# Attention and mixture block on 8 cores: key/value weights joined between the two turns of x, and the deviation applied to the keys behind their rotation

## The diff under test

It has two parts. TensorE no longer turns both halves of x first, each with a filler product behind it: it turns the first half, joins the weights of keys and values, turns the second half, and issues one filler. ScalarE copies in the same order: first half of `x_t`, joined weights, second half. The products for keys and values wait for the half of `x_t` that they read, no longer for both at their start. The second part is on VectorE: the multiply of the key table by `rstd1` is gone, the keys are rotated with the plain table into `rk_plain`, and one more multiply behind the rotation scales them by `rstd1` into `rk`.

```diff
--- before.py
+++ after.py
@@ -144,11 +144,12 @@
         ve1 = sb("ve1", [P, KT])
         rstd1 = sb("rstd1", [P, KT])
         x_t = sb("x_t", [P, S])
-        rope_k = sb("rope_k", [P, KT, 1, 2 * D])
+        rope_k = tab[:, TAB_K:TAB_Q].rearrange("p (t o c) -> p t o c", t=KT, o=1)
         rope_q = sb("rope_q", [P, KT, 1, 2 * D])
         rot_ka, rot_kb = sb("rot_ka", [P, KT, G, D]), sb("rot_kb", [P, KT, G, D])
         rot_qa, rot_qb = sb("rot_qa", [P, 2, KT, HG, D]), sb("rot_qb", [P, 2, KT, HG, D])
         rk = sb("rk", [P, KT * G, D])
+        rk_plain = sb("rk_plain", [P, KT, G * D])
         rq = sb("rq", [P, QT * H, D])
         rest_k = sb("rest_k", [P, KT * G, D])
         rest_q = sb("rest_q", [P, QT * H, D])
@@ -258,6 +259,7 @@
         xt_full, xt_done = sem("xt_full"), sem("xt_done")
         kv_full, q_full = sem("kv_full"), sem("q_full")
         rope_scaled, rot_k, rot_q, rk_done, rq_done = (sem(n) for n in ("rope_scaled", "rot_k", "rot_q", "rk_done", "rq_done"))
+        rk_turned = sem("rk_turned")
         k_high, rest_k_done, k_mid, k_low, k_repeated = (sem(n) for n in ("k_high", "rest_k_done", "k_mid", "k_low", "k_repeated"))
         q_high, rest_q_done, q_mid, q_low = (sem(n) for n in ("q_high", "rest_q_done", "q_mid", "q_low"))
         q_repeated = [sem("q_repeated0"), sem("q_repeated1")]
@@ -411,12 +413,15 @@
 
             act.wait_ge(wa_in, 16)
             nc.scalar.activation(wa_scaled[:, :], wa[:, 0:P], ACT.Copy, scale=-1.0 / E, accum_out=wa_less[:, :]).then_inc(wa_summed, 1)
-            for half in range(2):
+            def copy_turned(half):
+
                 act.wait_ge(xt_full, half + 1)
                 nc.scalar.activation(x_t[:, 2 * half * P:2 * (half + 1) * P], bank(half)[:, 0:2 * P], ACT.Copy).then_inc(xt_done, 1)
 
+            copy_turned(0)
             act.wait_ge(wkv_full, 1)
             nc.scalar.activation(wqkv[:, P:P + 2 * G * D], bank(6)[:, 0:2 * G * D], ACT.Copy).then_inc(wkv_done, 1)
+            copy_turned(1)
             act.wait_ge(wq_full, 1)
             nc.scalar.activation(wqkv[:, 0:P], bank(7)[:, 0:P], ACT.Copy).then_inc(wq_done, 1)
 
@@ -589,10 +594,6 @@
             last.then_inc(parts_padded, 1)
 
 
-            dve.wait_ge(rstd1_done, 1)
-            nc.vector.tensor_tensor(rope_k[:, :, 0, :], tab[:, TAB_K:TAB_Q].rearrange("p (t c) -> p t c", t=KT),
-                                    rstd1[:, :].rearrange("p (t o) -> p t o", o=1).to_broadcast([P, KT, 2 * D]), ALU.mult)\
-              .then_inc(rope_scaled, 1)
             def scale_query_table():
                 dve.wait_ge(rep_full, 1)
                 nc.vector.tensor_tensor(rope_q[:, :, 0, :].rearrange("p (t e) c -> p t e c", e=2),
@@ -668,17 +669,21 @@
                 dve.wait_ge(k_full, 1)
                 nc.vector.tensor_copy(k_t[:, 0, keys], bank(K_BANK).bitcast(BF16)[:, keys]).then_inc(k_copied, 1)
 
-            dve.wait_ge(rope_scaled, 1)
             dve.wait_ge(kv_full, 1)
             by_cos(k_src, rope_k, rot_ka[:, :, :, :])
             by_sin(k_src, rope_k, rot_kb[:, :, :, :], 0)
             by_sin(k_src, rope_k, rot_kb[:, :, :, :], 1).then_inc(rot_k, 1)
             dve.wait_ge(rot_k, 1)
-            nc.vector.tensor_tensor(rk[:, :, :], rot_ka[:, :, :, :].rearrange("p t h d -> p (t h) d"),
-                                    rot_kb[:, :, :, :].rearrange("p t h d -> p (t h) d"), ALU.add).then_inc(rk_done, 1)
+            nc.vector.tensor_tensor(rk_plain[:, :, :], rot_ka[:, :, :, :].rearrange("p t h d -> p t (h d)"),
+                                    rot_kb[:, :, :, :].rearrange("p t h d -> p t (h d)"), ALU.add).then_inc(rk_turned, 1)
+            dve.wait_ge(rk_turned, 1)
+            dve.wait_ge(rstd1_done, 1)
+            nc.vector.tensor_tensor(rk[:, :, :].rearrange("p (t h) d -> p t (h d)", t=KT), rk_plain[:, :, :],
+                                    rstd1[:, :].rearrange("p (t o) -> p t o", o=1).to_broadcast([P, KT, G * D]), ALU.mult)\
+              .then_inc(rk_done, 1)
             scale_query_table()
             key_high()
-            dve.wait_ge(rope_scaled, 2)
+            dve.wait_ge(rope_scaled, 1)
             dve.wait_ge(q_full, 1)
             by_cos(q_src[0], rope_q, rot_qa[:, 0, :, :, :])
             key_rest()
@@ -1071,24 +1076,28 @@
 
             keep_warm(8, HEAD_WARM)
             pe.wait_ge(ident_done, 1)
-            for half in range(2):
+
+            def turn(half):
+
                 pe.wait_ge(x_in[half], 16)
                 for i in range(2):
                     last = nc.tensor.transpose(bank(half)[:, i * P:(i + 1) * P], x_sb[:, 2 * half + i, :], ident_f[:, :])
                 last.then_inc(xt_full, 1)
-                keep_warm(1, HEAD_WARM)
+
             def join_weights(rows_of, cols, out, ready):
 
                 nc.tensor.matmul(out[:, 0:cols], wa[rows_of, 0:P], wa[rows_of, P:P + cols], start=True, stop=False)
                 nc.tensor.matmul(out[:, 0:cols], wa_less[rows_of, 0:1].to_broadcast([rows_of.stop - rows_of.start, P]),
                                  wa[rows_of, P:P + cols], start=False, stop=True).then_inc(ready, 1)
 
+            turn(0)
             pe.wait_ge(wa_summed, 1)
             join_weights(slice(QL, QL + KVL), 2 * G * D, bank(6), wkv_full)
+            turn(1)
             keep_warm(1, HEAD_WARM)
-            pe.wait_ge(xt_done, 2)
             pe.wait_ge(wkv_done, 1)
             for t in range(KT):
+                pe.wait_ge(xt_done, t // 2 + 1)
                 last = nc.tensor.matmul(kv_ps[:, t, :], x_t[:, t * P:(t + 1) * P], wqkv[:, P:P + 2 * G * D], start=True, stop=True)
             last.then_inc(kv_full, 1)
             join_weights(slice(0, QL), P, bank(7), wq_full)
```

## What the kernel has to compute

```python
def reference(x, Wqa, Wqb, Wkva, Wkvb, Wout, bout, wi, bi, wo, bo, lora_A, lora_B, gate_w, gate_b):
    # x: (4, 512, 128) f32; H = 16 query heads, KVH = 4 key/value heads, D = 8
    xn = (x - x.mean(-1)) / sqrt(x.var(-1) + 1e-5)        # layernorm without weights
    q = (xn @ Wqa @ Wqb).reshape(b, s, H, D)
    kv = (xn @ Wkva @ Wkvb).reshape(b, s, KVH, D, 2)
    k, v = kv[..., 0], kv[..., 1]
    q, k = _rope(q), _rope(k)      # pairs (x1, x2) -> (x1*cos - x2*sin, x1*sin + x2*cos)
    k, v = repeat(k, 4), repeat(v, 4)                     # over heads
    w = softmax(causal(einsum('bqhd,bkhd->bhqk', q, k) * D ** -0.5))
    x = x + einsum('bhqk,bkhd->bqhd', w, v).reshape(b, s, E) @ Wout + bout
    # then a layernorm and a top-2 mixture of 8 low-rank experts (d_ff 512), added to x
    return x + ffn(layernorm(x))
```

## The kernel as it stood

| what | value |
|---|---|
| time, median of 3 runs | 50.41 us (49.74 to 51.32) |
| time of the profiled execution | 50.54 us |
| span in that execution, slowest core (core 4) | 48.7 us |
| spans of the eight cores | 47.1 to 48.7 us |
| busy: PE, DVE, ACT, POOL | 89%, 61%, 54%, 34% |
| filler products in the chain after the first and second turn (L1069) | 0.43 us from 4.94, 0.43 us from 5.79 |

### Profiler output for the unedited kernel

One profiled execution on the slowest core, in us unless ns is written; L12 is line 12 of the kernel. 1 busy time (PEld: TensorE's weight loads), 2 busy tenths in 40 slices (PEclk: granted clock), 3 DMA queues, 4 the chain that ended last, 5 costly groups with the idle time before them and its releaser, 6 DMA issues.

```text
span 48.7 us, 1517 instructions; the slowest of 8 cores (47.1 to 48.7 us)
## 1 busy us (share of the span) xinstructions
PE 43.2 (89%) x592; PEld 28.8 (59%) x594; DVE 29.6 (61%) x102; ACT 26.3 (54%) x61; POOL 16.7 (34%) x65
## 2 busy tenths in 40 slices
PE   3999999987998968989999999999799699999900
PEld 1334368853525825556776778885646468889700
DVE  2205820859919999898979754404095896549130
ACT  0913520235289643997978997953356724940000
POOL 3989599100083467136552742400014000000000
DMA  0381066994000000000000000000000000000012
GB/s 0 49 278 63 0 7 19 161 426 201 0 0 0 0 0 20 0 7 0 13 0 0 0 13 0 0 20 0 0 0 0 0 0 0 0 13 0 0 34 74
DMA packets 1128, 1.71 MB, mean 35 GB/s; under 512 B 128, under 2 KB 992, under 8 KB 1120
## 3 DMA queue, kind: packets, MB, share of 16 engines
q1 hardware_dynamic: 720, 1.32, 12.2%
q10 hardware_dynamic: 400, 0.28, 2.0%
HBM read 1.47 MB, written 0.13 MB: 33 GB/s over the span
## 4 chain that ended last, share of the span: by engine, by line
PE 77%; ACT 10%; DVE 3%; issue 3%; DVEq 1%
PE ps L1069 16%; PE ps L1041 11%; PE ps L1217 7%; PE ps L919 5%; PE ps L1007 5%; PE ps L1209 4%; PE ps L984 4%; PE ps L1224 3%; PE ps L1062 2%; PE ps L1092 2%; PE ps L1077 2%; PE ps L1082 2%; ACT probs L486 2%; ACT v_aug L478 2%; ACT q_max_t L464 2%
## 5 line engine op out<-in xcount | busy, mean ns | idle before, releaser
L705 DVE TENSOR_REDUCE neg_max<-ps 128x2 f32<-128x512 f32 (+3 forms) x16 | 12.2, 818 | 1.8 <-PE ps L991 1.8
L1069 PE MATMUL ps<-const-bfloat16-1.0 128*128 128x512 bf16 x30 | 10.7, 464 | 1.0 <-PEq L1295 0.8
L486 ACT ACTIVATE probs<-ps 128x1024 f32<-128x1024 f32 (+1 forms) x12 | 10.3, 885 | 0.7 <-PE ps L1015 0.6
L1041 PE MATMUL ps<-probs,v_aug 128*32 128x64 f32 (+2 forms) x256 | 5.9, 235 | 0.0
L1069 PEld LDWEIGHTS ps<-const-bfloat16-1.0 128*128 128x128 bf16 x32 | 3.4, 115 | 3.5 <-issue 2.4
L1041 PEld LDWEIGHTS ps<-probs,v_aug 128*32 128x32 f32 x256 | 4.7, 109 | 1.0 <-issue 0.3
L984 PE MATMUL ps<-k_t,q_t 64*128 64x256 bf16 (+3 forms) x32 | 4.2, 301 | 0.3 <-ACT probs L486 0.2
L919 PE MATMUL ps<-ident_b,q_parts 128*128 128x128 bf16 x32 | 3.8, 222 | 0.6 <-ACT q_t L456 0.4
L1007 PE MATMUL ps<-q_max_t,k_t 64*128 64x128 bf16 (+1 forms) x72 | 4.0, 224 | 0.0
L314 POOL TENSOR_TENSOR rstd<-ve,neg_half 128x4 f32<-128x4 f32 (+1 forms) x2 | 1.8, 919 | 5.9 <-DVE ve L817 5.4
L1217 PE MATMUL ps<-u_t,wbig 128*128 128x256 f32 x16 | 3.8, 381 | 0.0
(11 more groups left out here) (153 smaller groups left out, 80.7 us busy)
## 6 DMA issues: line engine op xcount, KB each, us to landing
wbig<-w_big SPq DMA_DIRECT2D x1, 902.0 KB, 7.1
x_sb<-x SPq DMA_DIRECT2D x2, 128.0 KB, 3.5
tab<-tables ACTq DMA_DIRECT2D x1, 112.5 KB, 3.6
wa<-w_a ACTq DMA_DIRECT2D x1, 96.0 KB, 3.6
row_sb<-rows SPq DMA_DIRECT2D x1, 68.0 KB, 5.2
y<-y_sb SPq DMA_DIRECT2D x1, 64.0 KB, 1.6
y<-y_sb ACTq DMA_DIRECT2D x1, 64.0 KB, 1.6
```

The costliest lines, as they stand in the source:

```text
L486: nc.scalar.activation(probs[:, g, :, UNIT_PLACES[u], :], score_banks(("exp", g, u))[:, :, 0:n].rearrange("p i (s c) -> p i s c", c=P), AC ...
L705: last = nc.vector.tensor_reduce(neg_max[:, g, block, :], score_banks(("max", g, u))[:, :, at:at + (block + 1) * P], AX.X, ALU.max, negate ...
L1041: last = nc.tensor.matmul(pv_ps[32 * h:32 * h + 32, :].rearrange("p (t q) -> p t q", q=HALF) [:, first:last_block + 1:step, :], v_aug[:, j ...
L1069: nc.tensor.matmul(bank(warm_bank)[:, 0:cols], nc.const_aps.tensor(1.0, [P, P], BF16), nc.const_aps.tensor(1.0, [P, cols], BF16), start=Tr ...
```

## Timing with the edit

Change in run time: +4.2%.

After the change the kernel takes 52.38 us (median of 4 executions, 52.14 to 52.49), before it 50.86 us beside it. The ratio is 1.042, with a 95% interval from 1.032 to 1.051: slower. The forecast was 49.7 us and a range up to 50.5 us.

The account below looks back on a forecast made before the run. TensorE's sequence was taken as the bound: join, turn, filler and products stacked behind 4.94 us end 0.65 to 0.83 us earlier, the added VectorE multiply hidden in a wait; about 0.7 us less gives 49.7 us, range 49.0 to 50.5.

Parts of the forecast that it names:

- bring the products for keys and values forward by 0.65 to 0.83 us: On TensorE, key and value products end at 7.87 us instead of 8.52, or 0.83 us earlier if the second turn takes 0.43.
- The added multiply: On VectorE behind the keys' rotation: 128x128, about 0.3 us on the keys' path, falling into an existing wait.
- VectorE's wait for the query products: On VectorE before the queries' work: 0.55 us of waiting, said to take in the extra multiply.
- About 0.7 us less: Whole kernel: interleaved work from 10.33 us on moves by the whole 0.65 to 0.83 us, giving 49.7 us.
- The sum: On TensorE behind the first turn's end at 4.94 us: join 0.81, turn at most 0.61, filler 0.43, products 1.08, ending at 7.87.
- strongest way to the other side: With two fillers fewer TensorE gets its faster rate later; with the added multiply, about 1 us and more lost, 51.5 us; chance 0.09.

## Looking back

### Why the prediction was wrong

**The cause.** The change makes TensorE reach its higher rate late on some cores. On such a late core (a span of 50 us or more) a filler of 512 columns took 0.42 us, which is 1.2 GHz, until some time in its burst of six fillers from 11.34 us on, which took 2.00 to 2.55 us on the five late cores of the profiled execution and 1.49 us on an early one; on the others, the early ones, the higher level, 0.22 us or 2.4 GHz, was reached before 6 us. In the profiled execution a late core did its first expansion of keys 3.64 us after an early one (13.66 against 10.02 us), and its span was 3.6 us longer (50.6 against 47.0 us). After the change 15 of 32 core spans were late, before it 0 of the 200 on record, and each of the four executions after had at least two late cores, which set the metric: 52.38 us.

**Both halves of the change on TensorE take part.** With only the two fillers behind the turns taken out of the old order, 6 of 32 cores were late and the median was 52.38 us. With the new order and all three fillers again 6 of 32 were late. With both, as changed, 29 of 64, counted over the changed kernel and the one with only its part on TensorE and ScalarE, which took 52.40 us. With the late scaling of the keys alone there were none, and the ratio to before was 1.003 (0.995 to 1.010). So taking out the fillers and moving the join each bring late cores without the other, and together they bring more.

Both change the stretch from 4.1 to about 6.8 us, by the end of which every core of the profiled execution before was at the higher level. After the change that stretch holds the whole join (products of 32 rows and 64 columns, 1.04 us at the lower level) and one filler of 512 columns; before, it held two fillers, and the join began only at 5.97 to 6.15 us on the cores that rose last. TensorE counted as busy for all of the 3.00 us from 4 to 7 us in both, on the late core 5 after as on core 4 before, where the rate rose last. That it is the smaller share of wide products that delays the rise here is not shown. In the new order the share of late cores was 45% with one filler, 16% with two, 19% with three and 9% with five: the first step is large, the differences behind it are small for these counts. And with five fillers, all run between 4.55 and 8.56 us at the lower level, the rate of one traced core still rose only at about 10 us, among narrow products. Why the rise comes late on some cores and not on others stays open.

**Where the 3.6 us of a late core go.** By the start of the products for keys and values the late core is 1.06 us behind (6.64 against 5.58 us), in them it loses 0.73 us more (1.81 against 1.08), and by VectorE's first work on the queries it is 3.05 us behind (11.52 against 8.47 us). The last 0.6 us come from the six fillers that stand in the queue ahead of the first expansion: mostly at the lower level they take 2.49 us and end at 13.83 us by their record, after VectorE has finished the keys' split at 12.81 us, so that the expansion waits for them and not for the split.

**What in the prediction was right.** The new order was said to bring the products for keys and values forward by 0.65 to 0.83 us and the queries' rotation with them. On core 0, at the higher level from the first turn on in both profiles, the keys' rotation starts at 6.70 instead of 7.42 us and the queries' at 8.47 instead of 9.12 us. The added multiply of 0.29 us was said to fall into VectorE's wait for the query products; that wait, 0.46 us on this core, is gone, and the late scaling alone left the time as it was. About 0.7 us less was expected in the end: with the three fillers back in the new order, the two executions without a late core took 49.44 and 49.71 us, 0.985 of before (0.976 to 0.993), which is 0.8 us. That the size fits is in part luck. The sum saved two fillers at 0.43 us each. On core 0 before, they took 0.21 and 0.31 us to the start of the next product, and a further 0.26 us came from a wait that the sum did not have: from the start of the last filler to the products for keys and values it was 0.47 us before and is 0.21 us after, because ScalarE's copy of the joined weights is now done at 5.41 instead of 6.08 us.

**The step that failed.** The sum gave every product behind the first turn the duration it had on core 4 before, where the rate rose inside the join, and took the two fillers for time in the queue that could be saved. It put the join at 0.81 us and the products for keys and values at 1.08 us, and both at once with the fillers gone. On a late core the join took 1.04 us and these products 1.60 us behind the filler, and though the first turn ended at 4.76 us there and not at the 4.94 us of the sum, the products ended at 8.44 us and not at 7.87 us; by the queries' rotation that core was 3.05 us behind an early one. With the two fillers alone taken out, 6 of 32 cores were late, so they were not merely time to be saved. The prediction named a later rise as its strongest way to the other side, but gave it a chance of 0.09 and a price of about 1 us and more, 51.5 us. The mechanism of that rival is what came, and its price was too low: a late core stayed at the lower level over all of the narrow products behind the join, up to its burst of six fillers, and was 3.6 us behind an early core. The chance was too low as well: the working reads one core, where the metric is the slowest of eight. At 15 late spans of 32, all eight being early would come in less than 1% of executions if cores were independent (an estimate, 17/32 to the eighth power).

The sign could have been seen before. In the profiled execution before, the first filler behind the first turn took 0.38 us on some cores and 0.63 us on others, and the products for keys and values started at 5.83 us on core 5 and at 7.44 us on core 4: 1.6 us apart, most of it from the time of the rise (the first turn began 0.46 us apart). These are the rows of the two cores:

```profile
4.03 0.38 PE L1069 MATMUL ps<-const-bfloat16-1.0 128*128 128x512 bf16 x1
...
5.83 1.08 PE L1092 MATMUL ps<-wqkv,x_t 128*128 128x64 f32 x8
```

```profile
4.73 0.63 PE L1069 MATMUL ps<-const-bfloat16-1.0 128*128 128x512 bf16 x1
...
7.44 1.08 PE L1092 MATMUL ps<-wqkv,x_t 128*128 128x64 f32 x8
```

On core 4 the rise fell into the join, just ahead of the products for keys and values. So on that core the edit touches the very stretch in which the rate rises.

The Trainium skill, page "TensorE: Matmul & The Clock Gate", Part 1, says that the throttled state at 1.2 GHz is the default and that activity releases it, and that the moment of the change varies between runs of the same kernel. This trace agrees: the first fillers took 0.42 us each on every core, which is 1.2 GHz, and the rise comes at different times on the cores of one execution. The page also says that for modelling the ramp costs under 1% of a typical span; here the measurement decides otherwise: a late core took 50.6 us where an early one took 47.0 us.

### What to carry to other kernels

A product that nobody reads may still matter for the time: before fillers go, or narrow work moves ahead of them, look at how long a product of known size takes just before and after, on every core, and see how near the rise of the rate lies to the edit. If the rate rises at different times on different cores, a change there shifts a chance and not a duration, and with eight cores and the slowest as metric a small chance decides; read the spans of all cores of all executions, not one median. A reordering of this kind should be timed with and without its fillers: here the order with its fillers was worth 1.5% in the two executions where no core was late, and the kernel without them lost 4%.

### What was unexpected of the hardware

TensorE was busy for all of the time from 6 to 14 us on a late core (core 5 after), with the granted clock at 1.00, and stayed at the lower level for more than 6 us of it. There it ran the narrow products at that level, and the rise came while the wide fillers ran. That is no rule: with five fillers around turns and join, the rate of a late core rose at about 10 us among the narrow products. Late spans are not one level either: most were 50.0 to 51.0 us, two in other kernels were 52.1 and 52.4 us, and with five fillers seven of nine were at 53.0 us or a little more. No trace shows a core at these higher spans, so what it did is open.
